# A two-layer graph network: target matching over four columns from the second iteration on, and nine source columns fetched by the sync engine

**Trace summary.** One profiled execution on the slowest core, in us unless ns is written; L12 is line 12 of the kernel. 1 busy time (PEld: TensorE's weight loads), 2 busy tenths in 40 slices (PEclk: granted clock), 3 DMA queues, 4 the chain that ended last, 5 costly groups with the idle time before them and its releaser, 6 DMA issues.

```text
span 1439.9 us, 23870 instructions
## 1 busy us (share of the span) xinstructions
PE 1050.7 (73%) x6191; PEld 805.2 (56%) x6191; DVE 1165.9 (81%) x3896; ACT 772.7 (54%) x2040; POOL 1087.7 (76%) x984
## 2 busy tenths in 40 slices
PE   5777777778777756555564696767888888878874
PEld 3665555556565646555554364445656666656553
DVE  7999999999999999888889685556776777777652
ACT  3999988988988966655555232222222222222221
POOL 6777777777777717777777777878788888888885
PEclk9999999999999976877766598999998998999887
DMA  5788877877787655555554333333333333333332
GB/s 153 227 269 246 252 243 235 266 232 248 246 251 232 213 161 183 179 173 175 179 178 140 92 52 57 52 47 53 52 54 51 55 55 54 53 53 54 49 40 29
DMA packets 182160, 202.71 MB, mean 141 GB/s; under 512 B 25033, under 2 KB 134609, under 8 KB 182025
## 3 DMA queue, kind: packets, MB, share of 16 engines
q1 hardware_dynamic: 124111, 129.55, 27.7%
q0 software_dynamic: 56240, 71.10, 25.3%
q10 hardware_dynamic: 1674, 0.53, 0.2%
HBM read 90.62 MB, written 109.66 MB: 139 GB/s over the span
## 4 chain that ended last, share of the span: by engine, by line
POOL 51%; issue 18%; PE 11%; DVE 10%; DMA 6%; ACT 2%; ACTq 1%; SPq 0%; POOLq 0%; DVEq 0%
POOL out_dram L1297 14%; POOL out_dram L1199 12%; POOL XE L1283 7%; POOL XN L183 5%; POOL XE L183 5%; POOL O L183 4%; POOL R L183 4%; PE bank L1594 4%; DMA XE<-out_dram,gidx 3%; DVE st L541 2%; DVE BD L579 1%; PE bank L1543 1%; PE bank L1547 1%; DVE st L546 1%; DMA out_dram<-BS,sx 1%
## 5 line engine op out<-in xcount | busy, mean ns | idle before, releaser
L1199 POOL DMA_INDIRECT out_dram<-BD,BS x196 | 202.4, 1033 | 90.6 <-issue 58.5
L1283 POOL DMA_INDIRECT XE<-out_dram,gidx x188 | 187.6, 998 | 60.1 <-issue 52.8
L794 ACT ACTIVATE BD<-BD,nmr,rstd 128x128 f32<-128x128 f32 x392 | 171.7, 489 | 41.3 <-DVE nmr L562 41.3
L1146 PE MATMUL bank<-BD 128*128 128x128 f32 x392 | 110.3, 377 | 114.3 <-DVE BD L1017 114.3
L1297 POOL DMA_INDIRECT out_dram<-BS,sx x100 | 159.0, 1590 | 38.9 <-issue 30.9
L1297 POOL DMA_INDIRECT out_dram<-TS,sx x96 | 152.7, 1590 | 32.6 <-issue 28.7
L868 PE MATMUL bank<-wes,TS 128*128 128x132 f32 x392 | 99.2, 336 | 104.7 <-ACT TS L805 104.2
L1363 DVE TENSOR_SCALAR H<-bank,key 128x512 f32<-128x512 f32 x132 | 98.8, 748 | 87.8 <-PE bank L1510 87.8
L1146 PEld LDWEIGHTS bank<-BD 128*128 128x128 f32 x392 | 86.8, 273 | 125.2 <-issue 125.2
L868 PEld LDWEIGHTS bank<-wes,TS 128*128 128x128 f32 x392 | 60.1, 193 | 150.8 <-ACT TS L805 147.0
L1594 PEld LDWEIGHTS bank<-XN,H 128*128 128x128 f32 x1056 | 125.1, 195 | 18.0 <-issue 16.5
(11 more groups left out here) (238 smaller groups left out, 2997.0 us busy)
## 6 DMA issues: line engine op xcount, KB each, us to landing
out_dram<-BD SPq DMA_DIRECT2D x96, 512.0 KB, 3.4
BD<-out_dram SPq DMA_DIRECT2D x1024, 0.5 KB
base_rows<-BD SPq DMA_DIRECT2D x49, 256.0 KB, 4.6
BD<-base_rows SPq DMA_DIRECT2D x49, 256.0 KB, 3.4
H<-BD SPq DMA_DIRECT2D x49, 256.0 KB, 3.2
XN<-in_x_dram SPq DMA_DIRECT2D x13, 512.0 KB
BD<-bond_rows SPq DMA_DIRECT2D x49, 128.0 KB, 2.2
bond_rows<-in_edge_attr_dram SPq DMA_DIRECT2D x50, 125.0 KB
```

The lines of the kernel that those rows point to most:

```text
L794: last = nc.scalar.activation(OT[u][:, g, w:w + D], OT[u][:, g, w + D:w + 2 * D], ACT.Relu, bias=nmr[:, slot, t:t + 1], scale=rstd[:, slot ...
L1146: nc.tensor.matmul(ps[6][:, 0:D], DG[u][:, c, :], BS4[u][:, c, :], start=first, stop=final, skip_group_check=True)
L1199: pool.indirect_dma_start(out, bass.IndirectOffsetOnAxis(sidx[:, it * G4 + c:it * G4 + c + 1], 0), RO4[u][:, c, :], None, bounds_check=lim ...
L1283: pool.indirect_dma_start(XS4[u][:, c, :], None, halves, bass.IndirectOffsetOnAxis(gidx[:, j, 0:1], 0), bounds_check=None, oob_is_err=Fals ...
```

**Starting point.**

- median of three runs: 1449.07 us
- profiled execution: 1441.65 us
- its span: 1439.9 us
- message stage, first scatter-add to the last: 827.0 to 1432.6 us
- busy shares: PE 73%, DVE 81%, ACT 54%, POOL 76%

**Task.**

```python
h = jnp.maximum(_layernorm(x), 0.0)
bond_weights = jax.nn.sigmoid(bond_emb @ Wa + ba)
messages = jnp.concatenate([h[row], h[col], bond_emb], axis=-1)
messages = jax.nn.relu(messages @ W1 + b1) @ W2 + b2
messages = messages * bond_weights
h_new = jax.ops.segment_sum(messages, row, num_segments=h.shape[0])
return x + (h + h_new)
```

**Patch.** Matching over four columns begins at iteration 1 in place of 16. `S4`, `junk4` and `upto4` move to columns of `BD`, which the scatters of the sums stage read (L1199); VectorE therefore waits for all of these and fills `upto4` before the first match, no longer in iteration 14. `ROWED` becomes 5, 10, ... 45, nine columns in place of eight; since the first needs turns -2 and -1, SP issues 51 rows ahead of its loop. `DOUBLED` keeps the two index steps of the sums stage where they were. `junk4` is packed more tightly.

```diff
-                if it == WIDE:
+                if it == DOUBLED:
                     nc.vector.tensor_scalar(gsrc, gsrc, 2.0, None, ALU.mult).then_inc(sc_gathers, 1)
-                if it == WIDE + 2:
+                if it == DOUBLED + 2:
...
-        WIDE = 16
+        WIDE = 1
+        DOUBLED = 16
         SPREAD = ITS - 3
-        S4 = [H[:, 19200 + n * 2048:21248 + n * 2048] for n in range(2)]
-        junk4, upto4 = H[:, 23296:25344], H[:, 25344:25344 + G4 * P]
+        S4 = [BD[:, 2048 + n * 2048:4096 + n * 2048] for n in range(2)]
+        junk4, upto4 = BD[:, 256:256 + 10 * P], BD[:, 1536:1536 + G4 * P]
...
-        ROWED = range(7, ITS - 2, 5)
+        ROWED = range(5, ITS - 2, 5)
...
                 fetch_rows(it)
+            for turn in range(ROWED[0] - 2 - SPAN, 0):
+                fetch_rows(turn)
             every4(sp, body)
...
-                    nc.vector.scalar_tensor_tensor(junk4[:, c * G4 * P:c * G4 * P + w], bK[u % 2][:, 0:w], kc, upto4[:, G4 * P - w:],
+                    nc.vector.scalar_tensor_tensor(junk4[:, c * w // 2:c * w // 2 + w], bK[u % 2][:, 0:w], kc, upto4[:, G4 * P - w:],
...
-                if isinstance(it, int) and it >= WIDE:
+                if it >= WIDE:
...
-                if isinstance(it, int) and it == WIDE - 2:
-                    nc.vector.tensor_copy(upto4[:, 0:P], ltri[:, 0:P])
-                    nc.vector.tensor_copy(upto4[:, P:2 * P], ltri[:, 0:P])
-                    nc.vector.tensor_copy(upto4[:, 2 * P:4 * P], ltri[:, :])
...
+            for u in range(4):
+                dve.wait_ge(sc_done[u], 16 * G4 * (ITS // 4 + (u == 0)))
+            nc.vector.tensor_copy(upto4[:, 0:P], ltri[:, 0:P])
+            nc.vector.tensor_copy(upto4[:, P:2 * P], ltri[:, 0:P])
+            nc.vector.tensor_copy(upto4[:, 2 * P:4 * P], ltri[:, :])
             match(0, 0, True, False, 3 * FILLS)
```

**Estimate beforehand.** POOL was taken to bound the message stage; 8.7 + 1.3 - 1.2 = 8.8 us less took the profiled 1441.65 to 1432.9 us, and the 1449.07 median to 1440.3, range 1436.0 to 1447.0.

**Effect.**

| | before | changed |
|---|---|---|
| median, 12 runs each | 1446.17 us (1440.95 to 1449.92) | 1440.20 us (1433.46 to 1443.32) |
| profiled execution, its span | 1441.65, 1439.9 us | 1434.18, 1432.5 us |
| message stage, first scatter-add of iteration 0 to that of 48 | 600.0 us | 590.6 us |

A forecast was written before the change was run, and what follows sets the result against it.

The forecast's parts named there:

- Four columns from iteration 1: Message stage, POOL's iterations 1 to 15: groups of four scatters remove waits behind pairs; 187.4 us, a gain of 8.7 us.
- The ninth column: POOL's iterations 16 to 41: one more column fetched by SP saves one gather on POOL, 1.3 us gained.
- Rows ahead of the loop at no cost: SP's queue before the loop: 51 rows stand before block 4's bond rows, priced at nothing, with some 7 us cover.
- The start, 1.2 us: In front of POOL's iteration 1: one more index copy and PE's sums over four columns cost 1.2 us.
- the slack of 1.35 us: Before the change, between ACT's copy ending at 839.28 and POOL taking it at 840.63 for iteration 1.
- the second rival: Stage start: TensorE's clock rises only behind iteration 1's sums, 3.8 us more than forecast, 1444.1 us; chance 0.09.
- VectorE and the copies at nothing: VectorE: four-column matching hides, and three copies moved before the first match, about 0.7 us, cost POOL nothing.
- The waits: Rival, pair iterations: idle time comes from traffic and returns behind groups of four; gain only 2.2 us, 1446.9; chance 0.11.
- TensorE as the bound: Rival, wide iterations: PE at clock 0.50 needs 20.1 us, 7.3 too long; two such give 1455.0 us; chance 0.05.
- The ninth column's gain: A rival denied it: PE waits for SP's rows and the 1.3 us are given back, 1441.6 us; no chance given.

The follow-up runs named there:

- the step of four: The changed kernel with SP fetching every fourth column in place of every fifth, eleven columns: ratio 1.011, stage 615.2 us.
- the third run: The changed kernel with no edit, run as control beside the kernel with bond rows ahead of the index copies: median 1437.86 us, ratio 0.9948.
- second run: The changed kernel once more with no edit: ratio 0.991 to the kernel before, median 1438.42 against 1449.20 us.
- the sums twice: The changed kernel with every four-column sum on PE done twice: ratio 1.0254, stage 637.4 us.

**Why the prediction was right.**

The median went from 1446.17 to 1440.20, and 1440.3 was forecast from the first three runs of before. That is closer than the reasons deserve: before was measured 3 us lower over 12 runs than over the three, so the forecast difference of 8.8 us stands against 6.0 between the medians, and 7.8 by the ratio. In the profiled executions the stage lost 9.4 us from the first scatter-add on, and 7.5 us in all; its first gather came 1.8 us later (808.10 in place of 806.28), after stages that the change hardly touches. In the other traces this gather starts anywhere from 808.2 to 814.5 us, so the 1.8 says nothing of the change.

- *Four columns from iteration 1*: 187.4 us forecast, 187.5 to 188.1 us in the seven traces of the four kernels that have it and nothing added; 8.7 us of gain forecast, 8.1 measured. The mechanism is shown by the two halves of the change: the stretch is 187.9 us with four columns alone and 195.65 with SP's columns alone.
- *The ninth column*: 1.3 forecast, 1.65 measured, and 1.8 alone. One gather less is what it is; the rest is the spread of such a stretch (325.02 and 325.73 with five short iterations, 322.9 to 323.6 with six).
- *Rows ahead of the loop at no cost*: shown. SP's 51 rows took 19.1 us, as estimated from two groups (18.9), the first column was there in time, and the kernel without them has the same 37.5 us from PE's start to iteration 1 as those with them. How little room SP has is shown by the step of four: 32 rows an iteration make SP the bound.
- *The start, 1.2 us*: the mechanism was right, the working was not, and two deviations cancelled. POOL does not start 0.1 us behind ACT's copy but 0.83 (841.71 to 842.54), so the slack of 1.35 us in the sum was only about 0.5. With the ninth copy (0.66 us measured, 5.70 against 5.04), PE's start otherwise as before and the late clock that the earlier trace rows show, iteration 1 would come at -1.88 + 0.66 + 37.5 = 36.3 us, 1.9 later than before (an estimate from the table). In the profiled execution PE started 2.4 us later against the gathers, not 0.66, and the sums of iteration 0 ran at the upper clock, which the sum had at the lower. Together: 0.1 us from POOL's first gather to iteration 1 (34.44 against 34.35), 0.2 between iterations 0 and 1 (13.89 against 13.67). That so little was paid is luck. In the third run PE started as late and the clock rose late, and the start took 3.7 us more than in the first (38.13 against 34.44). This is near the 3.8 of the second rival, but not its case: the rival had the clock rise behind the sums of iteration 1, and these took 3.73 us at the upper clock there too (841.18). No run shows that case.
- *VectorE and the copies at nothing*: with four copies more in each iteration the price came to a few hundredths of a microsecond for a copy, so three at the start cannot be seen.
- *Rivals.* The waits did not stay: there is none in iterations 2 to 46 of the changed kernel but the 1.85 us of its second run, which is PE's, and in the kernel with SP's columns alone those behind single gathers moved to the short iterations. TensorE as the bound: at full clock its iteration is 13.26 us with the sums twice, so 9.5 without the second (3.73); between the sums of iterations 1 and 2 of the changed kernel lie 9.7 us, which leaves some 3 to spare. This rival needed a low clock, and it came once in three traces, for iteration 45, at a price of 1.55 us. The ninth column's gain is shown in the traces (iterations 16 to 41); the times are too coarse for it.

Open: what sets the time at which SP begins its index copies. They began 9.4 and 9.3 us ahead of POOL's first gather in the two kernels with eight of them, and 7.7 in the first trace of the changed kernel; but with nine copies in the same place it was 7.6 to 10.2 in the other traces, so the number of copies does not decide it. Wherever it falls, it moves PE's start and with it iteration 1.

**What to carry to other kernels.**

Where one queue is never idle, its instructions and the gaps between them give the time, and a change is worth the waits and the instructions that it takes off that queue: two ways to add them up (intervals between iterations; idle and busy time of the groups) should agree before one trusts either. Put what can be grouped behind one wait in a group, so that other work on the queue covers the landing of the last. And look at the start of a stage by itself: there the chain through PE decides, a small copy ahead of the first load lies on it, and where the clock rises moves it by more than the edit does. So compare starts only between traces whose clock rose at the same place of the chain.

**What the runs showed that I had not expected.**

- With copies of 128x256 fp32 values from SBUF to SBUF on VectorE added, POOL's indirect gathers took 1021 and 1015 ns in the mean, and with reductions of the same input (408 ns each, more time in all) 996, as in the changed kernel. The Trainium skill (SBUF — State Buffer, section "SBUF: two separate sides") says that such a copy locks GpSimd out of its descriptors; the prediction held the trace against it, from one row. The traces do not show such a lock either: gathers beside copies took hardly longer than the others (1.02 us both in the first trace, 1.02 and 1.01 in the second), and the whole cost was about a tenth of the copies' time.
- TensorE's granted clock rose before the sums of iteration 0 in two traces of the changed kernel and after them in the third, with the same instructions: 2.05 and 3.78 us for the same eight products, and 3.7 us between the starts of iteration 1 after POOL's first gather in the two where PE started alike (+0.52 and +0.63).
- Between the end of ACT's copy and POOL's scatter-add that waited for it lie 0.83 us (841.71 to 842.54), while POOL's usual gap is 0.30.
